# Filler products of bf16 constants on TensorE around two expert stages of a decoder

### What does this kernel compute?

```python
def moe_ff(x, gate_w, w1, w2, w3):             # layer 1: 8 experts, each token in its best 2
    xf = x.reshape(b * t, d)
    scores = xf @ gate_w
    topk_scores, topk_idx = jax.lax.top_k(scores, TOPK)
    topk_probs = jax.nn.softmax(topk_scores, axis=-1)
    weight = jnp.sum(jax.nn.one_hot(topk_idx, EXPERTS) * topk_probs[..., None], axis=1)
    h = jax.nn.silu(jnp.einsum('td,edh->eth', xf, w1)) * jnp.einsum('td,edh->eth', xf, w2)
    out_e = jnp.einsum('eth,ehd->etd', h, w3)
    return jnp.einsum('etd,te->td', out_e, weight).reshape(b, t, d)
...
# layer 2: 8 experts, each token in its best one
    for e in range(n_experts):
        ye = jax.nn.relu(x @ w1[e] + b1[e]) @ w2[e] + b2[e]
        out = out + jnp.where((expert_idx == e)[:, None], ye * expert_w[:, None], 0.0)
...
x = _layernorm(x + _L1_ffn_ref(...))           # expert stage of layer 1
x = _layernorm(x + _L2_attn_ref(...))          # attention behind it
x = _layernorm(x + _L2_xattn_ref(...))
x = _layernorm(x + _L2_ffn_ref(...))           # expert stage of layer 2
x = _layernorm(x + _L3_attn_ref(...))          # attention behind it
```

### What does the change do?

A helper `keep_busy` issues products of the bf16 identity with the identity repeated four times (512 columns) into the second bank of `up_ps`. It is called in both expert stages at the ready point of the gate weights, once per turn of the loop over sequences, behind the two ranking products, behind the products that hold the row marks, once more when the row numbers are known, and at the end of the stage when the first eight sequences are measured. The attention behind the first expert stage issues ten such products into its first score bank behind its first turn; the other attention stages issue none.

```diff
+            for _ in range(filler):
+                pe.matmul(s_ps[0][:, 0, :], core.ident_bf[:, :],
+                          core.ident_bf[:, :].unsqueeze(1).broadcast_to([P, 4, P]), start=True, stop=True)
             project_qk(0, 0)
...
         def tensor(pe):
+            def keep_busy(times):
+                for _ in range(times):
+                    pe.matmul(up_ps[:, 1].rearrange("p c t -> p (c t)"), core.ident_bf[:, :], core.ident_bf[:, :].unsqueeze(1).broadcast_to([P, 4, P]),
+                              start=True, stop=True)
+
             pe.wait_ge(after.taken.sem, after.taken.done(B - 1))
...
             pe.wait_ge(gate_loads.sem, gate_loaded)
+            keep_busy(8)
             for b in range(B + 1):
                 if b < B:
                     turn(b)
                 if b >= 1:
                     gate(b - 1)
+                keep_busy(1)
             pe.wait_ge(consts.sem, consts.done(5))
             pe.wait_ge(step.sem, step.done(3))
...
                       both[:, :, :].rearrange("p b e -> p e b"), start=True, stop=True).then_inc(ranked.sem, 1)
+            keep_busy(12)
             pe.wait_ge(firsts_marked.sem, firsts_marked.done(0))
...
             last.then_inc(held.sem, 1)
+            keep_busy(10)
+            pe.wait_ge(rows_known.sem, rows_known.done(0))
+            keep_busy(10)
             pe.wait_ge(owners.sem, owners.done(0))
             turn_rows(0)
...
                     bring_down(i - 1, pe.value_load(owner[0:1, i - 1:i], min_val=0, max_val=E - 1))
+
+            pe.wait_ge(y_mv.sem, y_mv.done(2 * GROUP - 1))
+            keep_busy(16)
...
-                                              after=experts_a, begun=True)
+                                              after=experts_a, begun=True, filler=10)
```

More of the change, by code:

```diff
@@ L395, in self_attention_stage @@
 def self_attention_stage(core, halves, wq, wk, wv, wo, out_bias, qkv_bias=None, causal=False, alibi=False,
-                         pre_norm=None, target=None, norm=True, context=None, context_turned=None, after=None, begun=False):
+                         pre_norm=None, target=None, norm=True, context=None, context_turned=None, after=None, begun=False, filler=0):
     nc, loads = core.nc, core.weight_loads()
```

### What did one profiled run look like?

One profiled execution on the slowest core, in us unless ns is written; L12 is line 12 of the kernel. 1 busy time (PEld: TensorE's weight loads), 2 busy tenths in 40 slices (PEclk: granted clock), 3 DMA queues, 4 the chain that ended last, 5 costly groups with the idle time before them and its releaser, 6 DMA issues.

```text
span 3047.0 us, 73166 instructions
## 1 busy us (share of the span) xinstructions
PE 2693.3 (88%) x26131; PEld 2215.5 (73%) x26189; DVE 1605.5 (53%) x3526; ACT 1412.8 (46%) x4543; POOL 1409.6 (46%) x1645
## 2 busy tenths in 40 slices
PE   7888897569989978978995889999996996999999
PEld 6777776447666656758994767878775995768888
DVE  7999999654456645561126763333333004556643
ACT  4666665434456647742226862223322335763210
POOL 3777777723356655543335662323232223663320
PEclk9999999769999989979997989999996998999999
DMA  3000000100000000027752020000005551010100
GB/s 100 2 2 2 2 2 2 56 30 1 24 15 14 17 20 1 0 84 237 240 195 77 0 95 8 11 10 7 10 19 178 180 171 53 0 49 29 53 10 20
DMA packets 96096, 154.49 MB, mean 51 GB/s; under 512 B 12256, under 2 KB 55904, under 8 KB 95600
## 3 DMA queue, kind: packets, MB, share of 16 engines
q1 hardware_dynamic: 89904, 134.92, 13.5%
q0 software_dynamic: 5952, 16.26, 1.5%
HBM read 136.74 MB, written 14.42 MB: 50 GB/s over the span
## 4 chain that ended last, share of the span: by engine, by line
PE 55%; POOL 4%; DVE 4%; issue 3%; ACT 3%; DMA 1%; SPq 0%; DVEq 0%; ACTq 0%; POOLq 0%
PE up_ps L2485 7%; PE e_out_ps L2503 5%; PE t_ps L664 4%; PE s_ps L650 3%; PE bank_a L1554 3%; PE bank_b L1554 3%; POOL probs L569 2%; PE bank_a L612 2%; PE bank_d L701 2%; ACT probs L798 2%; PE frame_ps L1633 2%; PE bank_d L620 2%; PE bank_b L1570 2%; PE bank_a L1570 2%; PE o_ps L690 2%
## 5 line engine op out<-in xcount | busy, mean ns | idle before, releaser
L569 POOL TENSOR_TENSOR probs<-probs,inv 128x512 f32<-128x512 f32 x320 | 327.9, 1039 | 277.8 <-DVE inv L919 277.5
L3437 POOL TENSOR_TENSOR hc<-h,bc 128x1024 f32<-128x1024 f32 x128 | 301.9, 2359 | 111.9 <-DVE h L3718 85.8
L798 ACT ACTIVATE probs<-s_ps,negmax 128x128 f32<-128x128 f32 (+1 forms) x768 | 297.1, 414 | 7.5 <-DVE negmax L879 6.0
L3718 DVE TENSOR_TENSOR_SCAN h<-da,dbu_ps 128x1024 f32<-128x1024 f32 x128 | 292.5, 2285 | 11.2 <-DVE dbu_ps L3730 4.6
L664 PE MATMUL t_ps<-ident,probs 128*128 128x128 f32 x1280 | 210.6, 288 | 57.7 <-POOL probs L569 49.5
L2485 PE MATMUL up_ps<-xT,w_lift 128*128 128x128 f32 x1984 | 234.3, 277 | 0.0
L664 PEld LDWEIGHTS t_ps<-ident,probs 128*128 128x128 f32 x1280 | 140.7, 142 | 124.9 <-POOL probs L569 58.4
L2485 PEld LDWEIGHTS up_ps<-xT,w_lift 128*128 128x128 f32 x1984 | 229.4, 194 | 0.1
L3665 ACT ACTIVATE da<-dta_ps 128x1016 f32<-128x1016 f32 x128 | 130.3, 1018 | 148.6 <-PE dta_ps L3527 148.3
L3527 PE MATMUL dta_ps<-dt,a_spread 32*128 32x128 f32 x2048 | 151.9, 287 | 44.6 <-ACT da L3665 20.8
L879 DVE TENSOR_REDUCE negmax<-s_ps 128x4 f32<-128x1024 f32 (+1 forms) x128 | 156.6, 1223 | 46.5 <-PE s_ps L650 44.5
(11 more groups left out here) (503 smaller groups left out, 6552.5 us busy)
## 6 DMA issues: line engine op xcount, KB each, us to landing
w_lift<-in_L_ffn_w SPq DMA_DIRECT2D x78, 512.0 KB, 4.7
w_lift<-in_L_ffn_w SPq DMA_DIRECT2D x23, 1024.0 KB, 5.0
cT<-in_ctx_turned SPq DMA_DIRECT2D x32, 256.0 KB, 2.6
w_down<-in_L_ffn_w SPq DMA_DIRECT2D x8, 1024.0 KB, 9.4
gathered<-expert_rows_out SPq DMA_DIRECT2D x12, 512.0 KB, 6.5
c_in<-in_ctx SPq DMA_DIRECT2D x16, 256.0 KB, 2.8
w_down<-in_L_ffn_w SPq DMA_DIRECT2D x8, 512.0 KB, 5.9
wkv<-in_L_xattn_Wkv SPq DMA_DIRECT2D x2, 2048.0 KB, 13.0
```

Source lines behind the costliest of these rows:

```text
L569: pool.tensor_tensor(probs[:, u % 2, i], probs[:, u % 2, i], inv[:, u % 2, HB * i:HB * (i + 1)].unsqueeze(2).broadcast_to([P, HB, W]), ALU ...
L798: last = act.activation(probs[:, u % 2, i, k, :], src, ACT.Exp, bias=negmax[:, u % 2, at], accum_out=sums[:, u % 2, at])
L3437: pool.tensor_tensor(hc[:, s % 4], h[:, s % 2], bc[:, j, 1, :].unsqueeze(1).broadcast_to([P, 2 * G, P]), ALU.mult).then_inc(hc_ready.sem, 1)
L3718: dve.tensor_tensor_scan(flat(h[:, s % 2]), flat(da[:, s % 4]), dbu_ps[s % 2][:, :, :, :].rearrange("p i g t -> p (i g t)"), 0.0, ALU.mult ...
```

### What were the times without the change?

| | before |
|---|---|
| median of 3 runs | 3044.0 us (3043.15 to 3044.74) |
| profiled execution | 3048.76 us, its span 3047.0 us |
| mean granted TensorE clock | 0.94 |
| TensorE busy | 2693.3 us (88%) |
| first expert stage, first turn / last gate product ends | 1334.19 us / 1355.07 us |
| one item of that loop on the chain of waits: transposes, gate products | 0.52 us, 0.65 us |
| TensorE idle ahead of that loop | 4.18 us |
| first row transpose of the first expert tile | 1380.40 us |
| up products of the first tile / of the second | 4.75 us / 3.57 us |
| first turn of the attention behind / its first query product | 1623.15 us / 1628.74 us |
| second expert stage, first turn / last gate product ends | 2321.65 us / 2339.94 us |
| first row transpose of its first tile | 2361.63 us |
| first query product of the attention behind it | 2551.49 us |
| a product of bf16 constants, 128x512, in the causal attentions | 0.378 to 0.635 us |
| a bf16 product, 128x78, in the expert stage | 0.263 us (median) |

### Faster or slower?

The kernel needs nearly the same time, 0.29% less.

The changed kernel takes 3035.38 us (median of 20 runs, 3028.57 to 3040.26) against 3043.49 us of the kernel before (20 runs, 3039.7 to 3050.3). The ratio is 0.9971, with a 95% interval of 0.9964 to 0.9977: 8.8 us less, between 7.0 and 11.0 us (the ratio is taken over all the runs; the two medians differ by 8.1 us).

The account below looks back on a forecast made before the run. TensorE at half its clock was taken as the bound. Terms 1.7 - 3.5 - 5.8 - 1.5 - 5.5 gave some -15 us, discounted to -12 us: 3032 us, 8 times in 10 between 3024 and 3042 us.

Parts of the forecast that it names:

- The loops: Both expert stages' routing loops: warm items save 3.5 and 5.8 us; fillers ahead of the second cost 1.7 us.
- The price of a filler: Each 512-column filler product on TensorE: estimated at 0.44 us cold and 0.22 us warm.
- The strongest rival: Routing loops: one filler an item doesn't hold the clock; 34 fillers add 15 us, 3054 us; slower given 0.08.
- the attention starts: Two attentions behind the expert stages: fillers in idle time save 1.9 us on queries/keys, 1 us on values each; -5.5 us.
- The first expert tiles: First tile of both expert stages: fillers behind ranking, row marks and row numbers, off the path, save perhaps 1.5 us.

### Why was the prediction right in the loops and wrong behind them?

**The main cause.** The kernel became 8.8 us faster (7.0 to 11.0 us) because TensorE keeps its full clock through the routing loops of the two expert stages. Before, the first loop took 20.88 us at a granted clock of 0.50 and the second 18.29 us at 0.56, with TensorE busy nearly all the time; after, they take 16.51 and 13.41 us at 1.00, with 8 fillers ahead and one in each item. That it is the clock, and not some other effect of the fillers, is shown by the kernel with only the filler in each item: its loops ran nearly all at 0.50, and it was 9.7 us slower than before. With the loops' fillers alone, ahead and in each item, the kernel took 0.9972 of the time before, 8.5 us less (5.2 to 11.9 us); with all others and without those of the loops it was not run, but its two halves gave 0.9997 and 0.9994, neither of them clear of no change. In three kernels with both sets of the loops' fillers, each traced once, the clock held in five of six loops; the one that lost it stood in the slowest of the 11 runs of its kernel.

**The loops, forecast at -7.6 us, gave -7.5 us.** The forecast was: 3.5 us in the first loop, where ScalarE's two copies of 0.456 us set the pace; 5.8 us in the second; and 1.7 us lost there because the 8 fillers ahead wait for the last context item and stand on the path. The traces have 4.37 us, 4.88 us and 1.74 us. The mechanism was right; that the sum came out within 0.1 us is luck, as two misses of 0.9 us cancel. In the first loop an item was put at 1.17 us before, but on the chain of waits its gate products alternate between 0.65 and 0.75 us, so that two items take 2.44 us; after the change two items take 1.96 us, 0.98 each where 0.95 was forecast. The second loop before was taken as cold from its first item, but its first 2.31 us ran at 1.00. In two other kernels that leave this loop as it was it took 19.26 us, by which the gain is 5.9 us; the traces of single executions don't settle it closer than that. The price of a filler at the full clock (0.22 us) was read rightly: the 8 end 1.74 us after they began. At half the clock it was put at 0.44 us, and the 34 fillers of the loops cost 9.2 us with the clock at 0.50 nearly throughout, 0.27 us each on average.

The Trainium skill, page "TensorE: Matmul & The Clock Gate", section "What's actually happening", says that the throttled state is the default and that activity releases it. The trace agrees where 16 fillers stand back to back: the clock rose from 0.50 to 1.00 during them. The table in that section of the Trainium skill gives the full clock to a busy engine; here TensorE was busy for 20.21 of 20.88 us at 0.50, so busy time in the record alone did not release it, and the measurement decides.

**The strongest rival.** The forecast named as its strongest opposite that a filler per item does not hold the clock, that the loops stay cold, and that 34 fillers of 0.44 us add 15 us: 3054 us. With the per-item fillers alone this is what happened: both loops cold but for the first 2.23 us of the second, 25.15 and 23.19 us, and the kernel 9.7 us slower (5.8 to 13.7 us). It took 3054.66 us against 3045.6 us; that this is the forecast's number is chance, as its price of a cold filler was too high and it counted on a partial gain in the attentions. With the 8 fillers ahead alone both loops fell to 0.50 some 4 us after their start, and the kernel took 0.9993 of the time before. In these traces only the two sets together hold the clock.

**The step that failed: the attention starts, forecast at -5.5 us.** The forecast put the 16 fillers near the end of each expert stage, and the 10 behind the first turn, into TensorE's idle time, and took the shorter query, key and value products as time saved on the path. With those fillers alone the kernel took 0.9997 of the time before (0.9987 to 1.0008); without them, the rest of the change was still 12.8 us faster (8.5 to 16.7 us). The traces, each of one execution, show where the gain went:

- The fillers do not all fit into idle time. In the first attention the query products waited for the 10 fillers and began 31.28 us after the last expert product instead of 29.74 us. In the second the 16 fillers took 6.32 us and held back the first turn, so that the query products began 24.77 us after the last expert product instead of 21.62 us. What the shorter products then saved was about as much. The value products ended 34.93 us after the last expert product in the first attention, against 36.17 us before and 35.02 us in the kernel that lacks only these fillers. In the second they ended 28.52 us after it, against 28.05 us before.
- Once TensorE is fast, ScalarE sets the pace of the first attention's start: it saves the normalised sequences, loads its table and exponentiates almost without a pause (busy for 7.99 of 8.00 us from 1630 us on). A faster TensorE only waited, 2.63 us for the first probabilities, where the kernel before had waited 0.69 us.
- In that wait the clock was lost again. It stood at 0.50 from 1634 to 1642 us, on the path, so the cold stretch was moved more than removed. The fourth query products began 60.23 us after the last expert product with the whole change, 57.59 us with these fillers alone, and 58.41 to 59.21 us in the six kernels without them: no gain that both kernels with them show.
- In the second attention the eighth query products began 94.16 us after the last expert product with the whole change, 92.54 us with these fillers alone, and 92.74 to 95.23 us in the six kernels without them.

**The first expert tiles, forecast at -1.5 us, are not settled.** The fillers around the ranking and the row numbers were to keep the clock up there. Where the clock survived the wait for the gathered rows, the first tile's up products took 3.74 us, and in the other first tiles of the three kernels traced with these fillers 5.10 and 5.36 us; it survived in two of six. With the fillers around the ranking and the row numbers alone the time was 0.9994 of the time before (0.9984 to 1.0005), which fits both zero and 1.5 us.

**The sum.** The forecast was 3032 us, between 3024 and 3042 us, and the kernel took 3035.38 us. The terms added up to some -15 us and were cut to -12 us for idle spots where the clock falls all the same; measured were -8.8 us. The -7.5 us of the loops alone lie within the measured interval; the -5.5 us of the attention starts were a term that gave nothing clear of zero (between 4.0 us less and 2.4 us more), and the -1.5 us of the first tiles can't be told from zero. That the time still came out inside the range is owed in part to the 3 us that were cut and to the width of the range, and not to the terms.

### What carries over to other kernels?

A TensorE that is busy nearly all the time can still run at half its clock, as it did here in loops of 128x128 transposes and products with 8 columns; read the granted clock of the stretch beside the busy time. Fillers paid here where TensorE was the limit at the half clock and their price at the full clock (0.22 us) was less than what an item saved. They did not pay ahead of products that could have started without them, nor where another engine set the pace once TensorE was fast. Test the fillers ahead of a loop and those inside it together and apart: here one half of the remedy alone gained nothing clear of zero (0.9993), and the other half alone cost 9.7 us.

### What was not expected of the hardware?

- The same loop, with the same filler in each item, ran at 1.00 or at 0.50 to its end, and how it was entered made a difference. With the 8 fillers ahead the second loop stayed at 1.00 for 13.41 us in all three kernels traced with both; without them it fell to 0.50 after 2.23 us and stayed there for 20.96 us with TensorE busy for all of it. Dense work does raise the clock: the 16 fillers back to back near the end of the first expert stage start at 0.50 and end at 1.00 within 5.87 us.
- How the clock comes out varies between executions. The first loop kept 1.00 for 16.51 us in the whole change, and in the kernel that lacks only the fillers around the attention starts, and lost it after 3.97 us in one execution of the kernel with the loops' fillers alone, whose runs spread from 3028.05 to 3044.82 us. The Trainium skill, same page and section, says that the window in which the chip measures activity is free-running, so that the point of the change shifts between runs. That the executions differ agrees with it; here the difference was more than a shift of the point, as the clock was held to the end of the loop in two of them and lost for the rest of it in one. What decided between them stays open.
